# Group norm and depthwise convolutions on eight cores: the order of a load and a store on the sync engine

## The chip, the cores and the metric

The kernel runs on one Trainium2 chip, on all 8 cores. Each core computes its own 48 of the 384 channels and does not talk to the others; they share the chip's memory. The metric is the device time in microseconds of the slowest core, and the median over runs counts. The cores are two dies: cores 0 to 3 and cores 4 to 7.

## The reference

The input x has the shape 32 x 384 x 56 x 56 in float32. It is normalised over groups of 12 channels, goes through five depthwise convolutions that are added up, and x itself is added to the sum:

```python
def _gn(v, G=32, eps=1e-5):
    g = v.reshape(B_, G, C_ // G, H_, W_)
    m = jnp.mean(g, axis=(2, 3, 4), keepdims=True)
    s = jnp.var(g, axis=(2, 3, 4), keepdims=True)
    return ((g - m) / jnp.sqrt(s + eps)).reshape(v.shape)

bias = (b77 + b53 + b35)[None, :, None, None]
out = dwconv(x, w77, 3, 3) + dwconv(x, w53, 2, 1) + dwconv(x, w35, 1, 2) \
    + dwconv(dwconv(x, w7w, 0, 3), w7h, 3, 0) + dwconv(dwconv(x, w5w, 0, 2), w5h, 2, 0) + bias
# the layer: x = x + conv(_gn(x))
```

## The kernel before, in words

**Tiling.** A core has 4 groups of 12 channels. A group is one set of statistics, so nothing of it can be normalised before its whole input has been read. A group is cut into 3 chunks of 4 channels; chunk (g, k) is chunk k of group g. The 128 partitions are 32 images times Q = 4 quarters of the image's 14 rows each, with 3 rows of halo above and below. The input lies in `xin`, which has XRING = 3 slots of one group each: groups 0, 1 and 2 have a slot of their own, and group 3 takes the slot of group 0 (g % 3). The result is added into `xin` in place and stored from there, so a chunk of group 3 can be loaded only when the same chunk of group 0 has been stored.

**The work of one channel.** ScalarE (ACT) and GpSimd (POOL) normalise it into `z`, PE transposes it in 9 tiles and a rest, ACT copies the high half (`xT`) and VectorE (DVE) the low half (`xL`, line 821), and PE multiplies with band matrices made of the taps. The convolution of a channel has two halves h: first h = 1, whose result ACT takes to `y` and POOL adds (line 574), then h = 0 (line 972 with 8 matmuls of 122x140), which DVE adds (line 829). PE waits for DVE's half sum of the channel before, ahead of its own h = 0.

**Statistics.** DVE reads each chunk in 7 pieces (line 776, 21 pieces for a group), between the half sums of the group that is being convolved. A table says how many pieces stand behind each channel. 14 pieces of a group are read one group earlier still (`N_EARLY`): those of chunks (3,0) and (3,1) stand behind channels 3 to 11 of group 1, those of (3,2) behind channels 0 to 2 of group 2. Counted over all groups that is from channel 15, from channel 20 and from channel 24 on. A piece of a chunk waits until the whole chunk has been loaded (`x_loaded`). The first piece of (3,0) stands behind the low part (line 821) that follows the half sum of channel 15, and ahead of the half sum of channel 16.

**SyncE (SP) issues nearly all transfers**, in one program order: first the loads of groups 0 and 1 and of chunks (2,0) and (2,1), with the bands of group 0, and then 12 turns, one for each chunk of each group. A turn (g, k) of the loop `steps` loads the band matrices of chunk (g + 1, k) (lines 335, 350 and 356), stores chunk (g, k) (line 364, four DMAs, one for each quarter of the rows) and loads the chunk that comes 8 further on (line 380, four DMAs). Only the first four turns have such a load: turn (0,0) loads (2,2), turn (0,1) loads (3,0), turn (0,2) loads (3,1) and turn (1,0) loads (3,2). The last three wait on `x_stored` for the store of (0,0), (0,1) and (0,2): in each case the store of the turn before.

Of the kernel before, what the change touches and what calls it, by code (L numbers as in the profile page):

```python
# [4 lines left out]
def bass_groupnorm_dwconv_kernel(nc: bass.Bass, x, weights, out):  # L5
# [9 lines left out]
    GROUPS = C // CG  # L15
    Q = P // B
# [30 lines left out]
    NCH = CG // CHUNK  # L47
# [18 lines left out]
    XRING = 3  # L66
    AHEAD = XRING * NCH - 1
# [41 lines left out]
    with ctx:  # L109
# [3 lines left out]
        def sem(name):  # L113
            return ctx.enter_context(nc.semaphore(name))
# [76 lines left out]
        x_stored = [sem(f"x_stored{k}") for k in range(NCH)]  # L191
# [46 lines left out]
        def wait(eng, semaphore, value):  # L238

            if value > 0:  # L240
                eng.wait_ge(semaphore, value)

        def last_group(g):
            return g == GROUPS - 1
# [6 lines left out]
        def x_rows(q):  # L251

            top = max(0, q * ROWS - PAD)
            return top, min(H, (q + 1) * ROWS + PAD) - top
# [23 lines left out]
        def wait_saved(eng):  # L278

            eng.wait_ge(strip_saved, 32)  # L280
            eng.wait_ge(chan_saved, 16)
            eng.wait_ge(rest_saved, 32)
            eng.wait_ge(bias_saved, 16)
# [54 lines left out]
        def load_band(eng, g, k):  # L338

            if g == 0:  # L340
                load_rows(eng, g, k, 0, IR, 0, ROWS)
            else:
                for r0 in range(0, IR, BAND_ROWS):
                    r1 = r0 + BAND_ROWS
                    load_rows(eng, g, k, r0, r1, max(0, IR - TAPS + 1 - r1), min(ROWS, IR - r0))

        def load_bias(eng, g, k):

            dst = band[KP:KB, k, :, :, :, :].rearrange("p r c a w -> p (r c a w)")
            eng.dma_start(dst, bass.AP(bias_strip.tensor, (g * NCH + k) * RUN,  # L350
                                      [[NB * RUN, 2], [1, RUN]])).then_inc(band_loaded[k], 16)

        def load_rest(eng, g, k):

            dst = rband[0:KR, k, :, :, :].rearrange("p r c w -> p (r c w)")
            eng.dma_start(dst, bass.AP(rest_strip.tensor, (g * NCH + k) * RRECORD,  # L356
                                      [[RLINE, KR], [1, RRUN]])).then_inc(band_loaded[k], 16)

        def store(eng, g, k):

            for q in range(Q):
                dst = bass.AP(out.tensor, (g * CG + k * CHUNK) * H * W + q * PIX,
                              [[C * H * W, B], [H * W, CHUNK], [1, PIX]])
                eng.dma_start(dst, xin[q::Q, g % XRING, k * CHUNK:(k + 1) * CHUNK, HALO:HALO + PIX]).then_inc(x_stored[k], 16)  # L364

        def store_channel(eng, g, i):

            dst = bass.AP(out.tensor, (g * CG + i) * H * W, [[C * H * W, B], [PIX, Q], [1, PIX]])
            eng.dma_start(dst, xin[:, g % XRING, i, HALO:HALO + PIX]).then_inc(x_stored[i // CHUNK], 16)

        @block.sync
        def _(sp):
            def load(g, slot, k, q0=0, q1=Q):

                for q in range(q0, q1):
                    top, rows = x_rows(q)
                    at = (top - (q * ROWS - PAD)) * W
                    src = bass.AP(x.tensor, (g * CG + k * CHUNK) * H * W + top * W,
                                  [[C * H * W, B], [H * W, CHUNK], [1, rows * W]])
                    sp.dma_start(xin[q::Q, slot, k * CHUNK:(k + 1) * CHUNK, at:at + rows * W],  # L380
                                 src).then_inc(x_loaded[slot][k], 16)

            def load_own(i):

                sp.dma_start(xin[:, 0, i, HALO:HALO + PIX],
                             bass.AP(x.tensor, i * H * W, [[C * H * W, B], [PIX, Q], [1, PIX]])).then_inc(own_loaded[i], 16)

            def load_bands(k):

                load_band(sp, 0, k)  # L390
                load_bias(sp, 0, k)
                load_rest(sp, 0, k)

            for i in range(CG):
                load_own(i)

            sp.wait_ge(chcol_ready, 1)
            sp.dma_start(bass.AP(chan_dram.tensor, 0, [[CHUNK, NB], [1, CHUNK]]), chcol[:, :]).then_inc(chan_saved, 16)
            sp.wait_ge(slots_zeroed, 2)
            load(1, 1, 0, 0, Q_FIRST)  # L400
            wait_saved(sp)
            load_bands(0)
            sp.dma_start(chan[:, :], bass.AP(chan_dram.tensor, 0, [[0, P], [1, C]])).then_inc(chan_loaded, 16)

            for e in range(NCH, AHEAD):
                if e == 2 * NCH:
                    sp.wait_ge(slots_zeroed, 4)
                load(e // NCH, e // NCH, e % NCH, Q_FIRST if e == NCH else 0)
                if e - NCH + 1 < NCH:
                    load_bands(e - NCH + 1)  # L410

            def steps(g):
                for k in range(NCH):
                    if not last_group(g):
                        wait(sp, half_done[0], g * CG + (k + 1) * CHUNK)
                        load_band(sp, g + 1, k)
                        load_bias(sp, g + 1, k)
                        load_rest(sp, g + 1, k)

                    if last_group(g) and k == NCH - 1:  # L420
                        for i in range(k * CHUNK, CG - 1):
                            sp.wait_ge(sum_done, g * CG + i + 1)
                            store_channel(sp, g, i)
                        continue
                    wait(sp, sum_done, g * CG + (k + 1) * CHUNK)
                    store(sp, g, k)

                    ahead = k + AHEAD
                    g2, k2 = g + ahead // NCH, ahead % NCH
                    if g2 < GROUPS:  # L430

                        before = g if k else g - 1
                        wait(sp, x_stored[(k - 1) % NCH], (before + 1) * (16 * Q))
                        load(g2, g2 % XRING, k2)

            for g in range(GROUPS):
                steps(g)
            for k in range(NCH):
                last = CHUNK if k == NCH - 1 else Q
                sp.wait_ge(x_stored[k], ((GROUPS - 1) * Q + last) * 16)  # L440
# [642 lines left out]
```

## Time and profile before

| what | value |
|---|---|
| median of 3 runs | 197.29 us (196.21 to 198.31) |
| profiled execution, whole | 195.42 us |
| its span, slowest core (core 1) | 193.6 us |
| spans of the cores | 188.1 to 193.6 us |
| PE busy, core 1 | 166.9 us, 86% |
| DVE busy, core 1 | 149.8 us, 77% |
| DMA, core 1 | 47.63 MB, mean 246 GB/s |
| queue of SP and its share of 16 engines | 46.69 MB, 76.5% |

A span runs from the first to the last instruction of a core; the time of an execution holds some 1.8 us more. Times in the trace are counted from the start of the core's span. PE is TensorE, DVE is VectorE, ACT is ScalarE, POOL is GpSimd, and SPq is the sequencer of SyncE, which issues the DMAs: the length of such a row is the time of issuing, and the landing is given apart from it.

### The profile page before, as it was taken

What the parts mean: (1) busy time and instruction counts of PE and PEld (TensorE: products, weight loads), DVE (VectorE), ACT (ScalarE), POOL (GpSimd) and SP (SyncE); (2) the same over time, 40 slices, a digit from 0 to 9 for tenths busy, and PEclk for the clock granted to TensorE, in tenths of its full rate; (3) what the DMA queues carried; (4) which work ended last, traced back from release to release, by engine and by line L of the source; (5) the groups of instructions that cost most, each with busy time, mean ns of one, the idle gap of its engine ahead of it and who ended that gap; (6) DMA issues with size and microseconds to landing.
All of it is one profiled execution on the core that took longest, in us unless ns stands there. A gap on an engine that the chain in (4) does not pass through costs nothing.

```text
span 193.6 us, 5050 instructions; the slowest of 8 cores (188.1 to 193.6 us)
## 1 busy us (share of the span) xinstructions
PE 166.9 (86%) x1938; PEld 156.6 (81%) x1938; DVE 149.8 (77%) x251; ACT 144.3 (75%) x185; POOL 131.7 (68%) x174
## 2 busy tenths in 40 slices
PE   0197978795997989998489999999999999999991
PEld 0134677694996879998389999999999999999991
DVE  5787666984999999998197889999775665755752
ACT  7362199797295599998347898997989989899630
POOL 7897059480663789786174888696778978867441
PEclk9999999999699999999958999999999999999997
DMA  5999959999999999998899999882904619071385
GB/s 154 244 303 312 202 176 295 307 276 317 347 281 337 348 300 297 289 245 311 251 263 319 227 288 331 314 267 89 354 4 162 231 31 349 14 292 45 128 326 213
DMA packets 17445, 47.63 MB, mean 246 GB/s; under 512 B 2168, under 2 KB 4701, under 8 KB 17422
## 3 DMA queue, kind: packets, MB, share of 16 engines
q1 hardware_dynamic: 17166, 46.69, 76.5%
q10 hardware_dynamic: 256, 0.63, 0.8%
q8 instruction: 15, 0.25, 0.6%
q14 instruction: 8, 0.07, 0.1%
HBM read 27.84 MB, written 19.47 MB: 244 GB/s over the span
## 4 chain that ended last, share of the span: by engine, by line
PE 44%; SPq 28%; DMA 16%; DVE 5%; issue 2%; ACT 2%; ACTq 1%; DVEq 0%
PE cps L972 19%; PE tps L939 14%; DMA xin<-in_x_dram 13%; SPq L380 11%; PE cps L985 9%; SPq L364 7%; SPq L335 5%; DMA bias_strip<-bstrip 3%; SPq L356 2%; SPq L350 1%; DVE xL L821 1%; DVE xin L829 1%; DVE bns L776 1%; ACT bstrip L696 1%; ACT rstrip L688 1%
## 5 line engine op out<-in xcount | busy, mean ns | idle before, releaser
L972 PE MATMUL cps<-band,xT 122*128 122x168 f16 (+1 forms) x864 | 78.0, 235 | 8.7 <-DVE xin L829 7.9
L574 POOL TENSOR_TENSOR xin<-xin,y 128x490 f32<-128x490 f32 x47 | 53.5, 1138 | 39.0 <-DVE xin L829 39.0
L645 ACT ACTIVATE xT<-tps 120x1280 f16<-120x1280 f32 x47 | 58.1, 1237 | 22.2 <-PE tps L936 22.2
L972 PEld LDWEIGHTS cps<-band,xT 122*128 122x128 f16 x864 | 63.8, 98 | 10.4 <-DVE xin L829 8.8
L821 DVE TENSOR_TENSOR xL<-tps,xT 120x1152 f16<-120x1152 f32 x47 | 63.4, 1349 | 1.8 <-ACT xT L645 1.8
L939 PE MATMUL tps<-ident,z 128*120 128x128 f32 x432 | 56.7, 278 | 2.1 <-ACT z L637 1.2
L939 PEld LDWEIGHTS tps<-ident,z 128*120 128x120 f32 x432 | 48.2, 140 | 3.6 <-issue 3.1
L637 ACT ACTIVATE z<-xin,norm 128x720 f32<-128x720 f32 x48 | 47.7, 995 | 2.1 <-DVE norm L815 1.9
L985 PE MATMUL cps<-band,xL 122*128 122x168 f16 (+1 forms) x432 | 46.6, 235 | 0.0
L829 DVE SCALAR_TENSOR_TENSOR xin<-cps,chan,xin 128x378 f32<-128x378 f32 (+1 forms) x49 | 29.8, 607 | 21.5 <-PE cps L985 21.1
L776 DVE BATCH_NORM_STATS2 bns<-xin 128x6 f32<-128x448 f32 x63 | 35.6, 613 | 7.8 <-DMA xin<-in_x_dram 7.8
L985 PEld LDWEIGHTS cps<-band,xL 122*128 122x128 f16 x432 | 33.0, 99 | 0.2 <-DVE xL L888 0.2
L660 ACT ACTIVATE y<-cps,chan 128x490 f32<-128x490 f32 x47 | 31.3, 667 | 2.1 <-PE cps L985 2.1
L521 POOL TENSOR_SCALAR z<-xin,norm 128x360 f32<-128x360 f32 x48 | 30.9, 644 | 2.2 <-ACT xin L708 1.5
L504 POOL TENSOR_SCALAR xin<-xin,inside,norm 128x672 f32<-128x672 f32 (+1 forms) x22 | 19.3, 878 | 0.1
L1012 PE MATMUL tps<-xin,neighbour 128*128 128x504 f32 x16 | 10.1, 765 | 10.4 <-DMA xin<-in_x_dram 10.3
L1012 PEld LDWEIGHTS tps<-xin,neighbour 128*128 128x128 f32 x16 | 3.5, 246 | 15.5 <-issue 15.5
L783 DVE BATCH_NORM_STATS2 bns<-xin 128x6 f32<-128x392 f32 x24 | 12.5, 557 | 3.5 <-DMA xin<-in_x_dram 3.1
L936 PE MATMUL tps<-ident,zr 128*120 128x128 f16 x48 | 10.5, 223 | 1.3 <-POOL zr L536 1.3
L536 POOL TENSOR_TENSOR zr<-zf,zr 128x160 f16<-128x160 f32 x12 | 5.9, 490 | 8.3 <-ACT zr L652 8.2
L976 PE MATMUL cps<-rband,xT 120*128 120x112 f16 x48 | 10.3, 215 | 0.0
L936 PEld LDWEIGHTS tps<-ident,zr 128*120 128x120 f16 x48 | 6.4, 135 | 1.7 <-POOL zr L536 1.5
(82 smaller groups left out, 81.7 us busy)
## 6 DMA issues: line engine op xcount, KB each, us to landing
out_dram<-xin SPq DMA_DIRECT2D x47, 392.0 KB, 5.2
xin<-in_x_dram SPq DMA_DIRECT2D x18, 560.0 KB, 11.4
xin<-in_x_dram SPq DMA_DIRECT2D x18, 476.0 KB, 12.4
xin<-in_x_dram SPq DMA_DIRECT2D x12, 392.0 KB, 8.9
rband<-rest_strip SPq DMA_DIRECT2D x12, 105.0 KB
band<-taps_strip SPq DMA_DIRECT2D x18, 56.2 KB
band<-taps_strip SPq DMA_DIRECT2D x3, 315.0 KB
band<-taps_strip SPq DMA_DIRECT2D x18, 28.1 KB
```

What stands on the lines that cost most here:

```text
L380: sp.dma_start(xin[q::Q, slot, k * CHUNK:(k + 1) * CHUNK, at:at + rows * W], src).then_inc(x_loaded[slot][k], 16)
L521: nc.gpsimd.tensor_scalar(z_tiles(n, NT_ACT, NT), x_tiles(g % XRING, i, NT_ACT, NT), norm[:, g % XRING, 0:1], norm[:, g % XRING, 1:2], ALU ...
L574: nc.gpsimd.tensor_tensor(xs, xs, y[:, i % 2, :].rearrange("p (r w) -> p r w", w=WIDTHS[1]), ALU.add).then_inc(sum_done, 1)
L637: nc.scalar.activation(z_tiles(n, 0, NT_ACT), x_tiles(g % XRING, i, 0, NT_ACT), ACT.Identity, bias=norm[:, g % XRING, 1:2], scale=norm[:, ...
L645: nc.scalar.activation(xT[0:KP, i % 3, :], tps[0:KP, i % 2, 0:(NT + 1) * P], ACT.Copy).then_inc(hi_ready, 1)
L660: nc.scalar.activation(y[:, i % 2, :].rearrange("p (r w) -> p r w", w=WIDTHS[1]), c_half(1), ACT.Identity, scale=chan[:, n:n + 1]).then_in ...
L776: return nc.vector.bn_stats(bns[:, s, :], xin[:, g % XRING, k * CHUNK:(k + 1) * CHUNK, at:at + STAT])
L821: nc.vector.tensor_tensor(xL[0:KP, i % 3, :], tps[0:KP, i % 2, 0:NT * P], xT[0:KP, i % 3, 0:NT * P], ALU.subtract).then_inc(lo_ready, 1)
L829: nc.vector.scalar_tensor_tensor(out=xs, in0=c_half(h), scalar=chan[:, n:n + 1], in1=xs, op0=ALU.mult, op1=ALU.add).then_inc(half_added, 1)
L939: return nc.tensor.transpose(tps[0:KP, i % 2, t * P:(t + 1) * P], z[:, i % 2, t * KP:(t + 1) * KP], ident[:, :])
L972: nc.tensor.matmul(dst[:, :, col:col + cols], xT[0:KB, i % 3, t * P:(t + 1) * P], mats[part][:, :, off:off + cols], start=(t, part) == (sp ...
L985: last = nc.tensor.matmul(dst[:, :, col:col + cols], xL[0:KB, i % 3, t * P:(t + 1) * P], mats[0][:, :, off:off + cols], start=False, stop= ...
```

## The change

In each turn the block that loads the chunk 8 further on moves from behind the store to ahead of it, with its wait on `x_stored`. It now stands behind the bands and ahead of the wait for the sums (`sum_done`) and of the store.

```diff
@@ in steps(g), for k in range(NCH): @@
                         load_bias(sp, g + 1, k)
                         load_rest(sp, g + 1, k)
 
+                    ahead = k + AHEAD
+                    g2, k2 = g + ahead // NCH, ahead % NCH
+                    if g2 < GROUPS:
+
+                        before = g if k else g - 1
+                        wait(sp, x_stored[(k - 1) % NCH], (before + 1) * (16 * Q))
+                        load(g2, g2 % XRING, k2)
+
                     if last_group(g) and k == NCH - 1:
...
                     wait(sp, sum_done, g * CG + (k + 1) * CHUNK)
                     store(sp, g, k)
-
-                    ahead = k + AHEAD
-                    g2, k2 = g + ahead // NCH, ahead % NCH
-                    if g2 < GROUPS:
-
-                        before = g if k else g - 1
-                        wait(sp, x_stored[(k - 1) % NCH], (before + 1) * (16 * Q))
-                        load(g2, g2 % XRING, k2)
```

On SP, turn (0,1) reads as follows before the change, from the bands of chunk (1,1) on; `out_dram<-xin` is the store of (0,1) and `xin<-in_x_dram` the load of (3,0):

```order
L335 DMA band<-taps_strip 30x1x480 [waits half_done0]
L335 DMA band<-taps_strip 30x1x960 x2
L335 DMA band<-taps_strip 30x1x480
L350 DMA band<-bias_strip 2x1344
L356 DMA rband<-rest_strip 120x448
L364 DMA out_dram<-xin 32x4x784 [waits sum_done]
L364 DMA out_dram<-xin 32x4x784 x3
L380 DMA xin<-in_x_dram 32x4x952 [waits x_stored0]
L380 DMA xin<-in_x_dram 32x4x1120 x2
L380 DMA xin<-in_x_dram 32x4x952
```

The same turn with the change:

```order
L335 DMA band<-taps_strip 30x1x480 [waits half_done0]
L335 DMA band<-taps_strip 30x1x960 x2
L335 DMA band<-taps_strip 30x1x480
L350 DMA band<-bias_strip 2x1344
L356 DMA rband<-rest_strip 120x448
L380 DMA xin<-in_x_dram 32x4x952 [waits x_stored0]
L380 DMA xin<-in_x_dram 32x4x1120 x2
L380 DMA xin<-in_x_dram 32x4x952
L364 DMA out_dram<-xin 32x4x784 [waits sum_done]
L364 DMA out_dram<-xin 32x4x784 x3
```

The four DMAs of the load, with the wait for the landing of store (0,0), stand ahead of the four of the store. Turns (0,2) and (1,0) change in the same way, with waits on `x_stored1` and `x_stored2`. In turn (0,0) load (2,2) moves too, and has no wait:

```order
@@ -31,8 +31,8 @@
 L350 DMA band<-bias_strip 2x1344
 L356 DMA rband<-rest_strip 120x448
-L364 DMA out_dram<-xin 32x4x784 x4
 L380 DMA xin<-in_x_dram 32x4x952
 L380 DMA xin<-in_x_dram 32x4x1120 x2
 L380 DMA xin<-in_x_dram 32x4x952
+L364 DMA out_dram<-xin 32x4x784 x4
```

The rows of PE, DVE, ACT and POOL are the same in both kernels.

## Rows read from the trace of the kernel before

**Rows 1.** The cores: span, mean granted TensorE clock.

```profile
core 1: 193.6 us, clock 0.968
core 3: 188.6 us, clock 0.990
core 7: 190.9 us, clock 0.978
```

**Rows 2.** The page, 40 slices of 4.84 us of core 1, in tenths.

```profile
PEclk9999999999699999999958999999999999999997
DMA  5999959999999999998899999882904619071385
GB/s 154 244 303 312 202 176 295 307 276 317 347 281 337 348 300 297 289 245 311 251 263 319 227 288 331 314 267 89 354 4 162 231 31 349 14 292 45 128 326 213
```

**Rows 3.** Timeline of PE, core 1: start, length, idle before; channels 16, 17, 18.

```profile
90.29 0.73 PE L972 MATMUL cps<-band,xT 122*128 122x140 f16 x8 [0.35 <-DVE xin L829]
97.43 1.25 PE L972 MATMUL cps<-band,xT 122*128 122x140 f16 x8 [3.45 <-DVE xin L829]
103.00 0.72 PE L972 MATMUL cps<-band,xT 122*128 122x140 f16 x8
```

**Rows 4.** The same of core 3: channels 16, 17, 18, 25 and 28.

```profile
89.62 0.73 PE L972 MATMUL cps<-band,xT 122*128 122x140 f16 x8 [0.35 <-DVE xin L829]
93.15 0.72 PE L972 MATMUL cps<-band,xT 122*128 122x140 f16 x8
96.14 0.72 PE L972 MATMUL cps<-band,xT 122*128 122x140 f16 x8
...
117.05 0.72 PE L972 MATMUL cps<-band,xT 122*128 122x140 f16 x8
...
127.92 0.73 PE L972 MATMUL cps<-band,xT 122*128 122x140 f16 x8 [0.50 <-DVE xin L829]
```

**Rows 5.** Timeline of DVE, core 1: the first piece behind channel 15.

```profile
95.90 0.63 DVE L776 BATCH_NORM_STATS2 bns<-xin 128x6 f32<-128x448 f32 x1 [4.41 <-DMA xin<-in_x_dram]
```

**Rows 6.** First to last issue, and landing, core 1: store (0,1), load (3,0).

```profile
L364 SPq DMA_DIRECT2D out_dram<-xin x4: 1662/1893/2381, 67.4 to 73.0; - x4
DMA to landing us min/median/max: 10.2/10.6/17.8
L380 SPq DMA_DIRECT2D xin<-in_x_dram x4: 609/647/1703, 75.4 to 77.4; - x4
DMA to landing us min/median/max: 8.7/11.4/18.4
```

**Rows 7.** Likewise: (2,2) and (3,2) of core 1, (2,2) of core 2.

```profile
L380 SPq DMA_DIRECT2D xin<-in_x_dram x4: 645/646/726, 60.4 to 62.5; - x4
DMA to landing us min/median/max: 10.3/13.0/16.1
L380 SPq DMA_DIRECT2D xin<-in_x_dram x4: 598/739/1044, 104.9 to 107.5; - x4
DMA to landing us min/median/max: 9.6/11.4/13.6
L380 SPq DMA_DIRECT2D xin<-in_x_dram x4: 605/654/2818, 61.7 to 63.7; - x4
DMA to landing us min/median/max: 8.9/11.6/17.3
```

**Rows 8.** The page's DMA issues: sizes, median to landing.

```profile
xin<-in_x_dram SPq DMA_DIRECT2D x18, 560.0 KB, 11.4
xin<-in_x_dram SPq DMA_DIRECT2D x18, 476.0 KB, 12.4
...
out_dram<-xin ACTq DMA_DIRECT2D x1, 392.0 KB, 2.8
```

**Rows 9.** Timeline of DVE, core 3: the first piece behind channel 24.

```profile
119.02 1.15 DVE L776 BATCH_NORM_STATS2 bns<-xin 128x6 f32<-128x448 f32 x2 [2.04 <-DMA xin<-in_x_dram]
```

**Rows 10.** Timeline of PE, core 7: channel 16.

```profile
93.78 0.73 PE L972 MATMUL cps<-band,xT 122*128 122x140 f16 x8 [0.35 <-DVE xin L829]
```

## The prediction

> **What bounds the kernel now.** I read the views in this order. The table of the cores first, because the time is that of the slowest one: core 1 ends at 193.6 us, core 3 at 188.6, core 7 at 190.9 [rows 1]. All run the same instructions on the same shapes, so what separates them are stalls. Then the slices of the page [rows 2]: slice 0 is the first; PEclk, the granted clock, is 9 or more in most and 5 in slice 20 (96.8 to 101.6 us), and the DMA engines stay at 8 to 9 from slice 6 to slice 26 (130.7 us). So the transfers keep up only just over two thirds of the span.
>
> Next PE's own times. One channel is one step of the loop, and the second of its two halves starts 2.99 us after that of the channel before when nothing is late: on core 3 it starts at 93.15 for channel 17 and at 96.14 for channel 18 [rows 4]. (Channels are counted 0 to 47 over the four groups.) On core 1 channels 16, 17 and 18 start at 90.29, 97.43 and 103.00 [rows 3]: 12.71 us for two channels, against 96.14 - 89.62 = 6.52 on core 3. So core 1 loses **6.19 us** here, and the mark at 97.43 says that 3.45 of it was PE idle behind DVE L829; the rest is work at the lower of the two clocks, 1.2 GHz: the same 8 matmuls take 1.25 us there and 0.73 before it.
>
> What DVE waited for stands in its timeline [rows 5]: it asks for a piece of group 3's statistics at 95.90 - 4.41 = 91.49 and sits there until 95.90. DVE runs in order, so the next half sum and the next low part are queued behind that wait, and PE waits for them. The data are chunk (3,0), whose four DMAs SP issues from 75.4 to 77.4; the last takes 18.4 us to land, at 95.8. In front of it the DMA engines had the store of chunk (0,1), issued from 67.4 on [rows 6].
>
> **The change part by part.** Four loads move: (2,2), (3,0), (3,1), (3,2), each of four DMAs (two of 560 KB and two of 476 KB, 2072 KB) ahead of the four DMAs (4 x 392, 1568 KB) [rows 8] of the store of the same turn. No DMA is added or dropped, and PE, DVE, ACT and POOL keep their programs. The loads no longer stand behind the wait for the POOL sums, but that gives nothing: SP comes to each of these stores later than their sums. The one other wait moves too: load (3,0) waits until store (0,0) has landed, (3,1) for (0,1), (3,2) for (0,2). Before, another store had been issued in between and the wait had been over; now it comes straight behind the bands, with the newest store still under way, and behind it SP holds the store of that turn and the bands of the next.
>
> (a) *Load (2,2) and store (0,0) change places.* Together they are the same bytes in the same stretch, so the pair ends where it ended: now the store lands last, at about the time at which the load did, 62.5 + 16.1 = **78.6 us** on core 1 [rows 7]. Load (2,2) itself lands earlier; nobody waits for it in either order. Cost nothing, as group 2's last pieces are read only from channel 12 on.
>
> (b) *Load (3,0).* It is held until 78.6, so it is issued 3.2 us *later* than the 75.4 of before [rows 6], but into queues that hold only one chunk's bands. Its own time: 2072 KB are 2.12 MB, at the 300 GB/s that the busy slices show [rows 2] 7.1 us, and the part that does not scale. For that the nearest row is the single store of 392 KB at the very end, 2.8 us from issue to landing [rows 8], of which 0.40 MB at 300 GB/s are 1.3, so 1.5; and about 0.65 for the first issue. That is 9.3 us, and landing at **87.9**. DVE asks at 91.5 [rows 5]. The wait of 4.41 us goes, with 3.6 us in hand. Bounds: 5.0 from the step between the last landings of store (0,1) and load (3,0) in full queues (73.0 + 17.8 = 90.8, then 95.8 [rows 6]), and 18.4 as now; the low one gives 83.6, the high one 97.0. I take 9.3, since the queues are nearly empty.
>
> (c) *The period of a turn.* (2,2) had landed at 78.6 and (3,2) at 107.5 + 13.6 = 121.1 [rows 7]: three turns in 42.5, or 14.2 us each, in full queues. Now each turn holds its load until the store before has landed. That adds the 1.5 us of (b) and an issue, 0.65, and gives back what the bands, queued behind the store, keep the engines busy in that gap, 0.29 MB by their shapes or 1 us. I take 14.2 + 2.15 - 1 = **15.3 us**, nearest to the mean of three turns that is measured. Bounds: 13.2, if the slowest engine alone sets the landing and catches up in the gap; 14.2 + 2.8 = 17.0, if nothing covers the gap and the whole of the isolated store's time is added.
>
> On this term a rule speaks against the change. The trace has 10.2 to 17.8 us for a store in full queues and 2.8 for one alone [rows 6, 8], and none where the issuing queue waits for the one it issued last. The Trainium skill, "DMA: Bandwidth & Descriptors", sections "Rules for kernel authors" and "Anatomy of one DMA", advises to issue early and to wait on the semaphore late, because a DMA has a fixed part of about 2.0 us, most of it the receipt of the write. By its figure in place of the 1.5, an estimate, the period would be 15.8 us and (3,2) would come 1.5 us later than below.
>
> (d) *Loads (3,1) and (3,2).* They land at 78.6 + 15.3 + 9.3 = 103.2 and at 78.6 + 30.6 + 9.3 = **118.5**. Who asks when: core 3 had no wait at channel 16 and shows the undisturbed pace. It asks for (3,2) at 119.02 - 2.04 = 116.98 [rows 9], 27.36 us behind its channel 16. On core 1, at the undisturbed pace, that is 90.29 + 27.36 = 117.65. (3,1) is asked for four channels earlier, at 105.7. So (3,1) is in time by 2.5 us and (3,2) **late by 0.9**. On core 2, whose load (2,2) lands at 63.7 + 17.3 = 81.0 [rows 7], (3,2) lands at 120.9; if it asks as core 1 does, that is 3.3 us late.
>
> What is late next is thus the same kind of wait at channel 24. Its price is in core 3's rows: a wait of 2.04 us made channels 25 to 28 take 127.92 - 117.05 = 10.87, where three undisturbed ones take 3 x 2.99 = 8.97: 1.9 us, 0.93 for each us waited [rows 4, 9].
>
> (e) *The later stores.* Nothing but SP's last wait and the slots needs them; the DMA row falls to 2 and 0 from 130.7 us on, so the queues then run empty [rows 2]. The bands of (2,0) and (2,1) stand behind the held loads, at about 101 and 116, and are used from channels 24 and 28 on, which core 3's pace puts at 90.2 + 8 x 2.99 = 114 and at 126. Nothing.
>
> **The sum.** Core 3 without its own loss would end at 188.6 - 1.9 = 186.7. Core 1 is 90.29 - 89.62 = 0.7 behind it at channel 16 and ends at 187.4 + 0.9 x 0.93 = 188.2; core 2, taken like core 1, at 187.4 + 3.3 x 0.93 = 190.5. But core 7 starts channel 16 at 93.78, 4.16 behind core 3 [rows 10], ahead of anything that the change can shorten; it had no wait at channel 16 of more than 0.35 us and gains nothing: it stays at 190.9 and becomes **the slowest core**. The gain is 193.6 - 190.9 = 2.7 us. The profiled execution took 195.42 in all, 1.8 more than its span, and the median of the runs, 197.29, is 1.9 above it. I set the gain against the median: 197.29 - 2.7 = **194.6 us**, 1.4% less.
>
> **The rivals.** A measurement of this kernel tells about 1% (2 us) from no change; I count by that.
>
> *A, forecast, 0.41:* as above, 194.6. For it: the 3.6 us in hand in (b), and that only the late core limits. Against: the margin in (d) is thin.
>
> *B, larger gain, 0.12:* in the median run no core starts late, and the late load is what separates the cores. Then the slowest is one between cores 1 and 2 of the sum, 188.2 to 190.5, and with the waits at channel 24 below the forecast 188.5: 5.1 less, so 192.2. For it: the runs lie 0.8 to 2.9 above the profiled one, room for longer waits at channel 16. Against: core 7's lateness stems from the start, which every run has.
>
> *C, no change, 0.34:* the wait moves whole from channel 16 to channel 24. With a period of 15.7 to 16.4 core 2's (3,2) lands at 121.7 to 123.1, 4.1 to 5.4 us late, and the clock falls again as in slice 20 [rows 2]: as large a loss as today's, where 4.41 us waited cost 6.19 [rows 3, 5]. Time 196.5 to 198.5, at the middle 197.3. Against: the late core has 4 us more time.
>
> The rule of "DMA: Bandwidth & Descriptors" in the Trainium skill leads to this case.
>
> *C, further,* includes the case that the slowest core of most runs is late from the start by more than core 7.
>
> *D, slower, 0.13:* serialisation on SP. At the upper bound of 17.0 (3,2) lands on core 2 at 81.0 + 34.0 + 9.3 = 124.3, 6.7 us late; at 0.93 per us and 1.8 for the clock (6.19 less 4.41) that is 8.0 us on 187.4, so 195.4, and about 1.5 more if the bands behind the same wait also come late: 196.9 against 193.6, so 200.6. It decides from a period of about 16.4 on.
>
> That the change does nothing, since (3,0) is held anyhow, falls under C: it would show (3,0) landing at 93 or later.
>
> **How the numbers follow.** Faster by over 1% needs 195.3 or less: B and nearly all of A, 0.50. Slower by over 1% is D and the tail of C, 0.13. The rest, 0.37, is within 1%. The range goes from B with a little more (191.8) to the middle of C's upper half (198.4) and leaves out D. The forecast's own range is 193.3 to 195.6.
>
> **What would show it.** In the timeline of SP: the load of (3,0) starts at 77 to 81, right behind the landing of store (0,0), and the four loads stand about 15 us apart. In DVE's: no wait near 91; at channel 24 (about 117) a wait of 0 to 3 us. In the slices: PEclk without the 5 in slice 20, DMA with short dips near 78, 93 and 108. In the cores' table: the cores 1 and 2 fall to 188 to 190, and a core late from the start is slowest. It would be wrong if (3,0) landed after 91.5, if the loads stood over 16 us apart, or if the slowest core were one with a long wait at channel 24.

## The result: slower by 0.6 to 1.5%, the wait has moved from channel 16 to channel 24

The changed kernel takes **198.82 us** (median of 4 runs, 198.16 to 199.64) against 196.75 us for the kernel before (median of 4, 194.57 to 198.31); the ratio is 1.0147, 95% interval 1.0093 to 1.0200. The forecast was 194.6, and its range ended at 198.4. In a later series the ratio was 1.0062 (1.0014 to 1.0111). So it is slower in both comparisons, by something like 0.6 to 1.5%. The profiled execution took 198.16 us in all. Some executions are slow (the cores of one die take over 1% longer at a lower clock, or the whole lies over 1.5% above the fastest of its kernel), and ratios are formed of the fast ones alone while medians are over all, so that the two differ a little; the traced executions of the kernel before and of runs 4 and 10 were slow by this rule.

The table of the cores after the change (span, granted clock):

```profile
core 1: 189.1 us, clock 0.995
core 2: 196.4 us, clock 0.974
...
core 6: 191.7 us, clock 0.982
core 7: 186.5 us, clock 0.997
```

The slowest is core 2, not a core that was late from the start: core 7, the one that the forecast rested on, ends first. The answers to [rows 2], the granted clock and the DMA share in 40 slices of 4.91 us, core 2:

```profile
PEclk9999999999699999999999999759999999999999
DMA  5999969999999983499569939999874718171285
```

The drop of the clock has gone from slice 20 to slices 25 and 26 (122.8 to 132.6 us), and the DMA row, 8 to 9 before from slice 6 to 26, has dips: 8, 3 and 4 in slices 14 to 16, 5 and 6 in slices 19 and 20, 3 in slice 23. Those are the three holds. SP's queue on core 2 (start, length of issuing; L380 are the loads (2,2), (3,0), (3,1), (3,2)) shows them:

```profile
57.40 5.04 SPq L380 DMA_DIRECT2D xin<-in_x_dram  x4
62.49 3.30 SPq L364 DMA_DIRECT2D out_dram<-xin  x4
...
79.42 2.66 SPq L380 DMA_DIRECT2D xin<-in_x_dram  x4
82.13 2.80 SPq L364 DMA_DIRECT2D out_dram<-xin  x4
...
96.76 3.56 SPq L380 DMA_DIRECT2D xin<-in_x_dram  x4
...
114.05 3.02 SPq L380 DMA_DIRECT2D xin<-in_x_dram  x4
```

The list of SP's waits on that core gives the reason (total, times, longest):

```profile
SPq L380 <- DMA out_dram<-xin: 20.3, 3, 7.4
```

SP stands 20.3 us before three loads, waiting for the landing of a store (16.5 to 21.0 us on the eight cores); the kernel before has no such row on any core. The loads of group 3 are 17.3 us apart. The last one lands late (first to last issue, then min/median/max to landing, load (3,2)):

```profile
L380 SPq DMA_DIRECT2D xin<-in_x_dram x4: 599/662/967, 114.0 to 116.1; - x4
DMA to landing us min/median/max: 5.6/7.6/10.4
```

That is 116.1 + 10.4 = 126.5. DVE, which had asked for it at 119.6, shows the answer to [rows 5] and [rows 9]: no DMA wait near 91 any more, a short one at channel 20 and a long one at channel 24:

```profile
108.46 1.15 DVE L776 BATCH_NORM_STATS2 bns<-xin 128x6 f32<-128x448 f32 x2 [1.72 <-DMA xin<-in_x_dram]
126.57 1.15 DVE L776 BATCH_NORM_STATS2 bns<-xin 128x6 f32<-128x448 f32 x2 [6.96 <-DMA xin<-in_x_dram]
```

And PE, the answer to [rows 3], for channels 25, 26 and 27 of core 2:

```profile
119.68 0.72 PE L972 MATMUL cps<-band,xT 122*128 122x140 f16 x8
128.29 1.26 PE L972 MATMUL cps<-band,xT 122*128 122x140 f16 x8 [5.45 <-DVE xin L829]
133.08 0.72 PE L972 MATMUL cps<-band,xT 122*128 122x140 f16 x8
```

Two channels take 13.40 us instead of 5.98: 7.4 us lost, more than the 6.19 that core 1 had lost at channel 16. Again the 8 matmuls behind the idle time take 1.26 us, the lower clock.

**Where the period comes from.** A period is here the time from the issue of one load of group 3 to that of the next. The two periods of core 1 in the kernel before, (3,0) to (3,1) and on to (3,2) (stretch, length, busy time and number of instructions of PE, PEld, DVE, ACT and POOL, clock, DMA share, GB/s; PEld is PE's loading of weights):

```profile
75.40:92.60 17.20, 16.69 (x207) 16.25 (x205) 16.02 (x25) 14.91 (x18) 13.59 (x17) 1.00 0.91 294
92.60:104.90 12.30, 8.85 (x80) 8.65 (x79) 7.91 (x18) 6.03 (x8) 4.41 (x8) 0.72 0.94 263
```

and the same two of core 2 with the change:

```profile
79.40:96.80 17.40, 16.88 (x209) 16.45 (x207) 17.29 (x31) 15.09 (x20) 13.15 (x18) 1.00 0.84 230
96.80:114.05 17.25, 16.69 (x214) 16.32 (x212) 15.08 (x24) 15.23 (x19) 13.88 (x18) 1.00 0.79 236
```

Length by (1 - share) is the idle time of the DMA engines: 1.5 and 0.7 us before, 2.8 and 3.6 us after. The cores differ, so the table takes the mean of both periods over all eight, each from issue to issue, and the landings of the first and the last load of group 3 (earliest to latest core). Runs 5 to 9 are told below; each row is one traced execution.

| kernel | ratio | period, us | DMA idle in a period, us | (3,0) landed | (3,2) landed |
|---|---|---|---|---|---|
| before | 1 | 14.2 | 0.6 | 89.3 to 95.8 | 117.8 to 121.1 |
| changed | 1.0147 | 16.0 | 3.1 | 86.2 to 91.4 | 115.9 to 126.5 |
| changed, run 1 | 1.0062 | 16.4 | 3.5 | 87.6 to 91.9 | 118.0 to 128.6 |
| run 5, quarters | 0.9791 | 14.5 | 1.0 | 86.8 to 91.6 | 117.7 to 122.6 |
| run 6, quarters in the old order | 1.0036 | 14.0 | 0.2 | 90.8 to 94.7 | 117.4 to 124.9 |
| run 7, hold in the old order | 1.0377 | 16.2 | 4.3 | 91.9 to 97.9 | 122.9 to 130.3 |
| run 8, half a store ahead | 0.9824 | 14.8 | 1.5 | 89.9 to 93.0 | 117.6 to 123.2 |
| run 9, bands late | 1.0232 | 16.7 | 4.5 | 88.5 to 91.7 | 119.1 to 125.8 |

So the change gains at (3,0) and loses at (3,2), and what it adds is idle time of the DMA engines: 2.5 us in a period, of which 1.8 us remain in its length. One hold close up, the same view of core 2 in steps of 2 us around 96.8:

```profile
92.00:94.00 2.00, 1.83 (x21) 1.66 (x21) 1.97 (x7) 0.64 (x2) 1.74 (x4) 1.00 1.01 167
94.00:96.00 2.00, 2.00 (x30) 2.00 (x28) 2.00 (x3) 2.00 (x4) 1.53 (x2) 1.00 0.66 160
96.00:98.00 2.00, 2.00 (x28) 2.00 (x27) 2.00 (x4) 2.00 (x3) 1.90 (x4) 1.00 0.29 77
98.00:100.00 2.00, 2.00 (x27) 2.00 (x25) 1.93 (x9) 1.71 (x4) 0.81 (x3) 1.00 0.63 183
100.00:102.00 2.00, 2.00 (x30) 2.00 (x28) 2.00 (x3) 2.00 (x3) 2.00 (x3) 1.00 0.68 112
102.00:104.00 2.00, 2.00 (x28) 2.00 (x27) 2.00 (x4) 1.69 (x2) 1.83 (x3) 1.00 0.74 197
104.00:106.00 2.00, 2.00 (x27) 2.00 (x25) 1.62 (x3) 1.81 (x4) 1.84 (x3) 1.00 0.92 315
```

The share falls *before* the store has landed (0.66 from 94 on), and it is not back soon after the load's first issue at 96.76: it stays at 0.63 to 0.74 until 104. The trace says why it falls early. Each DMA lands in sixteen parts, each of which raises its semaphore by one, so the landing of a store is 64 steps (that is the 16 * Q of the wait). For this store on core 2 they come from 89.8 to 96.7 us. With a semaphore for each DMA (run 5) one sees a single DMA: the first of store (0,0) on its core 2, issued at 65.04, has thirteen steps from 70.4 to 73.1 and the last three at 77.7 and 77.8. The wait lasts until the last step, and in the meantime the share falls to 0.29. The forecast had taken the gap from a store landing alone.

### The profile page after: what moved, and what is told of

The parts are those of the page before. It is cut to its first block, busy times and chain, and to the rows that moved or that the text cites. A ratio compares the mean times of both kernels' runs of the same rounds, so it can differ in the third digit from the quotient of the medians.

```text
span 196.4 us, 5050 instructions; the slowest of 8 cores (186.5 to 196.4 us)
## 1 busy us (share of the span) xinstructions
PE 165.8 (84%) x1938; PEld 155.8 (79%) x1938; DVE 149.3 (76%) x251; ACT 144.0 (73%) x185; POOL 132.1 (67%) x174
## 4 chain that ended last, share of the span: by engine, by line
PE 46%; DMA 25%; SPq 15%; DVE 9%; issue 2%; ACT 1%; POOL 1%; DVEq 0%; POOLq 0%; ACTq 0%
PE cps L972 19%; PE tps L939 15%; DMA xin<-in_x_dram 13%; PE cps L985 10%; DMA chan_dram<-chcol 6%; SPq L380 6%; DMA out_dram<-xin 5%; SPq L385 4%; DVE bns L776 4%; DVE xL L821 3%; DVE xin L829 2%; SPq L335 1%; SPq L356 1%; SPq L364 1%; SPq L350 1%
## 5 line engine op out<-in xcount | busy, mean ns | idle before, releaser
L1012 PE MATMUL tps<-xin,neighbour 128*128 128x504 f32 x16 | 9.5, 722 | 11.2 <-DMA xin<-in_x_dram 11.2
L783 DVE BATCH_NORM_STATS2 bns<-xin 128x6 f32<-128x392 f32 x24 | 12.7, 559 | 2.5 <-DMA xin<-in_x_dram 2.4
L976 PE MATMUL cps<-rband,xT 120*128 120x112 f16 x48 | 10.3, 215 | 0.0
L619 ACT ACTIVATE xin<-tps 128x504 f32<-128x504 f32 x4 | 2.1, 588 | 7.8 <-PE tps L1012 7.8
## 6 DMA issues: line engine op xcount, KB each, us to landing
xin<-in_x_dram SPq DMA_DIRECT2D x18, 476.0 KB, 10.2
```

## The experiments

Two theories stand against mine in the runs. Mine (G): the hold is what costs, since each load now waits for the store that was issued last. Rival O: the order of loads and stores in the queues costs, hold or not. Rival N: the kernels differ by how late their cores start. Every ratio is against the kernel before on the same chip; its medians there were 199.23 us (runs 2 to 5), 198.87 us (runs 1 and 8 to 10) and 196.97 us (runs 6 and 7), so only ratios can be set side by side, and a time in an expectation is to be read against 196.75.

**1. The changed kernel again.** No edit.

> The changed kernel unaltered, timed beside the others on one chip. Theory G (the hold): 1.0 to 2.0% above the kernel before, with DVE waits at channel 24 on most cores and none at channel 16. Rival N (the cores differ only by how late they start): within 0.7% of the kernel before.

Measured: 1.0062 (1.0014 to 1.0111), less than G's lower end of 1.0%. On no core a wait at channel 16, on six a DVE wait at channel 24, up to 7.66 us on core 1. The interval excludes no change only barely. N alone would fit its size, but not the place of the waits.

**2. Only load (3,0) ahead.**

```diff
-                    if g2 < GROUPS:
+                    if g2 < GROUPS and (g2, k2) == (3, 0):
...
                     store(sp, g, k)
+                    if g2 < GROUPS and (g2, k2) != (3, 0):
+                        wait(sp, x_stored[(k - 1) % NCH], (before + 1) * (16 * Q))
+                        load(g2, g2 % XRING, k2)
```

> Only load (3,0) stands ahead of the store of its turn; (2,2), (3,1) and (3,2) stay behind theirs. Theory G (the hold: each load waits for the landing of the store issued last, the DMA engines run dry meanwhile, and over three turns that makes (3,2) late at channel 24): store (0,0) lands near 72 as in the kernel before, so (3,0) is issued at 72 and lands by 85, no DVE wait at channel 16; only one short hold, so (3,2) lands at 117 to 120 and channel 24 waits 0 to 2.5 us. Span of the slowest core 190 to 192, time 193 to 195, faster than both kernels. Rival O (loads ahead of stores are bad by their order in the queues, the hold does not matter): 196.5 or more. Rival N (the two kernels differ by how late cores start, not by the loads): 196.7 as before.

Measured: 0.9899 (0.9841 to 0.9957), faster. One exchange of the four helps, so that "loads ahead of stores are bad" (O) does not hold. No core waits at channel 16. The ratio lies inside what I expected (193 to 195 against 196.75 is 0.981 to 0.991), but (3,2) is a miss: I expected it at 117 to 120, and it landed at 123.5 to 124.8. SP's queue on core 0 has

```profile
73.50 3.12 SPq L380 DMA_DIRECT2D xin<-in_x_dram  x4
...
96.46 2.64 SPq L380 DMA_DIRECT2D xin<-in_x_dram  x4
```

23 us between (3,0) and (3,1), since the latter has two stores ahead of it now. Channel 24 then waits 1.3 to 4.6 us, on core 0 the most, and channel 20 waits 0.4 to 2.5 us on six cores:

```profile
124.34 1.15 DVE L784 BATCH_NORM_STATS2 bns<-xin 128x6 f32<-128x448 f32 x2 [4.56 <-DMA xin<-in_x_dram]
```

**3. Only (3,1) and (3,2) ahead**, the same edit with those two named.

> Loads (3,1) and (3,2) stand ahead of their stores, (2,2) and (3,0) behind them as in the kernel before. Theory G: (3,0) lands near 95 as before and channel 16 waits 1 to 5 us; (3,1) is held to 91, (3,2) to about 107, and lands at 117 to 120, which a core that lost time at channel 16 does not wait for: 195.5 to 198, like the kernel before. Rival O: two of the four exchanges, so half of the loss of the changed kernel on top of the wait at channel 16: 198 to 200.

Measured: 0.9936 (0.9894 to 0.9978). Channel 16 waits 1.5 to 6.3 us on seven cores, channel 24 on none. Against O, as G has it; slightly better than G's "like the kernel before".

**4. Only (2,2) ahead**, likewise.

> Only load (2,2) stands ahead of store (0,0). Theory G: store (0,0) lands near 78 instead of 72, so load (3,0), still behind store (0,1), is held 2 to 4 us longer and lands at 96 to 99: channel 16 waits 5 to 8 us on the worst cores, 197.5 to 200 us. If this exchange costs nothing, as the prediction had it for its own landing: 196 to 197.5.

Measured: 0.9994 (0.9946 to 1.0042). Its time is that of "costs nothing". Of my reasoning only the hold was right: load (3,0) is issued at 80.4 to 82.5 instead of 73.0 to 77.4, held 4.6 to 6.9 us. But it landed at 92.0 to 95.7, against 89.3 to 95.8 in the kernel before and 96 to 99 as I expected, and the wait at channel 16 did not grow to 5 to 8 us; it is 1.4 to 2.4 on five cores. At channel 24 all eight wait, 0.5 to 5.6 us; but the traced execution took 201.76 us, the longest of the ten, so these waits are likely larger than those behind the ratio.

**5. A semaphore for each quarter of the rows**, with all four loads ahead. The load of quarter q writes only the partitions that the store of quarter q reads.

```diff
-        x_stored = [sem(f"x_stored{k}") for k in range(NCH)]
+        x_stored = [[sem(f"x_stored{k}_{q}") for q in range(Q)] for k in range(NCH)]
...
-                        wait(sp, x_stored[(k - 1) % NCH], (before + 1) * (16 * Q))
-                        load(g2, g2 % XRING, k2)
+                        for q in range(Q):
+                            wait(sp, x_stored[(k - 1) % NCH][q], (before + 1) * 16)
+                            load(g2, g2 % XRING, k2, q, q + 1)
```

> All four loads ahead of the stores as in the changed kernel, same DMAs in the same program order, but a semaphore for each quarter of the rows: the load of quarter q waits only for the store of quarter q of the turn before. Theory G: in core 2 of the changed kernel the first quarter of a store lands some 4 to 5 us before the last, so the hold shrinks by that much; the loads stand 14 to 15 us apart instead of 16 to 17, (3,0) in time, channel 24 waits 0 to 2 us, 193 to 195.5 us. Rival O: the order of the DMAs is that of the changed kernel, so 198 to 199.5. Rival N: 198.8 as well.

Measured: **0.9791** (0.9741 to 0.9841), 194.66 us against 199.23. The DMAs and their order are those of the changed kernel; only the hold is finer. On core 2 SP has the loads of group 3 11.9 and 13.5 us apart, the shortest of the eight cores; the mean of all is 14.5, as expected, against 16.0 and 16.4 in the changed kernel:

```profile
77.86 3.53 SPq L380 DMA_DIRECT2D xin<-in_x_dram  x4
...
89.73 4.48 SPq L380 DMA_DIRECT2D xin<-in_x_dram  x4
...
103.23 6.94 SPq L380 DMA_DIRECT2D xin<-in_x_dram  x4
```

The same view as above, for these two periods, has DMA shares of 0.91 and 0.92 where core 2 of the changed kernel has 0.84 and 0.79:

```profile
77.90:89.70 11.80, 11.80 (x150) 11.74 (x151) 11.80 (x18) 10.99 (x14) 9.87 (x13) 1.00 0.91 313
89.70:103.20 13.50, 12.99 (x162) 12.62 (x160) 13.32 (x27) 11.53 (x16) 10.51 (x14) 1.00 0.92 268
```

No core waits at channel 16, one waits 1.72 us at channel 24. O and N both fall here. SP itself still stands 11.9 to 18.7 us before the loads, not much less than the 16.5 to 21.0 of the changed kernel, but in pieces between which it issues: what has gone is the idle time of the DMA engines (1.0 us in a period against 3.1). So it is the dry queues that cost, and not the standing of SP.

**6. The control: quarters in the old order.** The same semaphores, the block back behind the store.

> A control: the kernel before, its DMAs in their old order, with a semaphore for each quarter of the rows. There the wait for the store of the turn before is over when SP comes to it, so Theory G expects nothing: within 0.7% of the kernel before. If the quarters help by themselves, their gain of 2% shows here too.

Measured: 1.0036 (0.9994 to 1.0078). The finer semaphores give nothing where nothing is held. This trace, in which all transfers have the order of the kernel before, also has waits at both places: 1.1 to 3.3 us at channel 16 on four cores, 0.2 to 3.8 us at channel 24 on five. So the old order is not free of late loads at channel 24 either.

**7. The hold without the change of order.**

```diff
                         before = g if k else g - 1
+                        if (g2, k2) != (2, 2):
+                            wait(sp, x_stored[k], (g + 1) * (16 * Q))
                         wait(sp, x_stored[(k - 1) % NCH], (before + 1) * (16 * Q))
```

> The kernel before, its DMAs in their old order (store, then load), with one wait more: each of the three loads of group 3 is also held until the store of its own turn has landed. Theory G (the hold is what costs): the queues run dry three times, without even bands to do; (3,0) is issued after store (0,1) has landed, at 80 to 88, and lands at 90 to 98, so channel 16 waits 0 to 6 us, the loads stand 15 to 18 us apart, (3,2) lands at 120 to 130 and channel 24 waits 3 to 8 us: 1 to 4% above the kernel before, although no DMA has changed its place. Rival O (the order is what costs): within 0.7% of the kernel before.

Measured: 1.0377 (1.0324 to 1.0431). Not one DMA has changed its place. The view by stretches, core 1, has the idle time, and DVE's timeline its effect at channels 16 and 24:

```profile
86.00:104.00 18.00, 16.93 (x207) 16.19 (x206) 16.64 (x32) 14.92 (x19) 12.24 (x16) 1.00 0.73 228
104.00:122.00 18.00, 16.93 (x214) 16.38 (x212) 15.76 (x22) 15.09 (x19) 15.46 (x19) 1.00 0.69 229
```

```profile
96.49 0.63 DVE L778 BATCH_NORM_STATS2 bns<-xin 128x6 f32<-128x448 f32 x1 [1.18 <-DMA xin<-in_x_dram]
...
130.30 1.15 DVE L778 BATCH_NORM_STATS2 bns<-xin 128x6 f32<-128x448 f32 x2 [6.29 <-DMA xin<-in_x_dram]
```

This and run 5 show it from both sides: a hold alone makes a loss, and the order without most of the idle time makes a gain. This hold is harder than that of the changed kernel (SP stands 18.9 to 24.3 us, the DMA engines are idle for 4.3 us in a period), and (3,0) lands no earlier than in the kernel before, so the 3.8% are not the price of the hold in the changed kernel.

**8. Half of the store ahead of the hold**, with the coarse semaphores: something to do in the gap.

```diff
+                        if before >= 0:
+                            wait(sp, sum_done, g * CG + (k + 1) * CHUNK)
+                            store(sp, g, k, 0, Q // 2)
+                            stored = Q // 2
                         wait(sp, x_stored[(k - 1) % NCH], (before + 1) * (16 * Q))
                         load(g2, g2 % XRING, k2)
...
-                    store(sp, g, k)
+                    store(sp, g, k, stored)
```

> The changed kernel with its coarse semaphores, but two of the four DMAs of the store are issued ahead of the hold, the load behind it and then the other two. Theory G: the engines have 0.8 MB, some 2.7 us, to do in the gap, so their busy share between two loads is 0.9 or more against 0.79 to 0.87 and the loads stand 14 to 16 us apart instead of 16 to 17; (3,0) lands 2 to 3 us later than in the changed kernel and is just in time. 0.5% below to 0.7% above the kernel before. Rival O: like the changed kernel, 1 to 2% above.

Measured: 0.9824 (0.9757 to 0.9890), better than I expected. The two periods of core 1, which was the slowest:

```profile
80.10:95.40 15.30, 14.79 (x187) 14.36 (x186) 15.19 (x26) 13.00 (x18) 11.18 (x14) 1.00 0.90 257
95.40:110.80 15.40, 15.39 (x197) 15.21 (x195) 13.93 (x24) 14.61 (x19) 12.53 (x17) 1.00 0.91 256
```

Share 0.90 and 0.91, as foreseen (0.85 to 0.93 on all cores); (3,0) comes just in time or up to 1.5 us late, and channel 24 waits at most 4.5 us.

**9. The bands behind the load**: the cover of the hold taken away.

```diff
-                    if not last_group(g):
-                        wait(sp, half_done[0], g * CG + (k + 1) * CHUNK)
-                        load_band(sp, g + 1, k)
-                        load_bias(sp, g + 1, k)
-                        load_rest(sp, g + 1, k)
-
                     ahead = k + AHEAD
...
                         load(g2, g2 % XRING, k2)
 
+                    if not last_group(g):
+                        wait(sp, half_done[0], g * CG + (k + 1) * CHUNK)
+                        load_band(sp, g + 1, k)
+                        load_bias(sp, g + 1, k)
+                        load_rest(sp, g + 1, k)
```

> The changed kernel, but in each turn the bands of the next group stand behind the load instead of ahead of it, so that nothing covers the hold. The prediction put this cover at 1 us for a turn. If that is right, the three loads of group 3 stand 1 us further apart each and (3,2) lands about 2 us later: 1% above the changed kernel. If the gap comes from the engines finishing a store at different times, the bands cover little of it and the time is within 0.5% of the changed kernel.

Measured: 1.0232 (1.0165 to 1.0299), 1.7% above the changed kernel, but not for the reason given. The loads are 16.7 us apart in the mean of the cores, against 16.0 and 16.4 in the two traces of the changed kernel. So the cover by the bands is worth 0.3 to 0.7 us of a period, and that would not be 1.7%. In idle time of the DMA engines it is worth more, 4.5 us in a period against 3.1 and 3.5: 1.0 to 1.4 us, about what the prediction took off. DVE waits for no load at either channel. It is PE that waits, for the bands themselves, at channels 20 and 24 (timeline of PE, core 2, start of the half h = 1):

```profile
109.63 1.53 PE L972 MATMUL cps<-band,xT 122*128 122x168 f16 x10 [3.79 <-DMA rband<-rest_strip]
125.52 0.88 PE L972 MATMUL cps<-band,xT 122*128 122x168 f16 x10 [2.21 <-DMA rband<-rest_strip]
```

PE waits for bands on every core, 4.8 to 9.1 us in all, on four of them at channel 16 as well. So when the bands are held too, they are the next thing to come late; I put most of this loss down to them, which no further run tests.

**10. The best of both**: quarters, with (2,2) behind its store as before and the three loads of group 3 ahead (the edit is against run 5).

```diff
-                    if g2 < GROUPS:
+                    if g2 < GROUPS and (g2, k2) != (2, 2):
...
                     store(sp, g, k)
+                    if (g2, k2) == (2, 2):
+                        load(g2, g2 % XRING, k2)
```

> A semaphore for each quarter of the rows, the three loads of group 3 ahead of the stores, and load (2,2) behind store (0,0) as before the change. Theory G: store (0,0) lands near 72, so (3,0) begins some 5 us earlier than with load (2,2) ahead, and all later loads with it: no wait at channels 16 and 24 on any core, 2 to 3% below the kernel before, up to 1% below the version with quarters and all four loads ahead. Rival O (what counts is the order, not the hold): as the changed kernel less what load (2,2) costs, 0 to 1.5% above the kernel before.

Measured: **0.9761** (0.9681 to 0.9841), 194.66 us against 198.87. Of the waits only 0.41 us at channel 24 on one core is left. The ratio rests on three executions, and the run is not told apart from run 5: the intervals overlap nearly whole. What now separates the cores (189.7 to 193.2 us) is ahead of the change: waits of 2.6 to 3.4 us for group 2's data near 58 us on four cores.

## Why the prediction was wrong

**(a) (2,2) and store (0,0): landing right, "cost nothing" not settled.** The store landed at 78.1 us on core 1, against 78.6. Nobody waited for (2,2). But because (3,0) is held for this store, the exchange moves the start of the whole chain: with all four loads ahead (3,0) is issued at 77.0 to 80.7, and with (2,2) behind its store, in run 2, at 73.2 to 76.5. As a time no price was found: the exchange alone is 0.9994 (run 4), and runs 5 and 10, which differ in it, are not told apart.

**(b) (3,0): right.** It was issued at 78.1 and landed at 88.4 on core 1 (forecast 78.6 and 87.9); the wait at channel 16 is gone on all cores. Its own time was 10.3 us there against 9.3, and 9.2 to 12.7 us on the eight cores. So the landing of the lone store of [rows 8], scaled by the bytes, was a fair but low estimate.

**(c) The period of a turn: the step that failed.** Forecast 15.3 us; measured 14.6 to 17.3 by core, 16.0 as the mean, and 17.3 on the core that sets the time, beyond the upper bound of 17.0. The mechanism had been named; the term that was too small is the gap. It was put at 1.5 + 0.65 = 2.15 us from a store landing alone, less 1 us for the bands. By the idle time of the DMA engines the bands give back 1.0 to 1.4 us (run 9), so that term was about right, but without their cover a period has 4.5 us idle against 0.6 in the kernel before: the gap is 3.9 us and not 2.15. Not all of it is lost, since the transfers themselves took less time between the holds (length by share fell from 13.6 to 12.9 us): the period grew by 1.8 us in the mean (2.2 in run 1), where 1.15 had been forecast, and by 3.1 on core 2, counted from the forecast's 14.2. What the estimate left out is that the parts of a store in full queues land apart. On core 2

```profile
L364 SPq DMA_DIRECT2D out_dram<-xin x4: 627/669/708, 82.1 to 84.3; - x4
DMA to landing us min/median/max: 9.3/11.6/12.5
```

a quarter of store (0,1) was in at 91.4 and the last part at 96.8, and [rows 6] had said so beforehand with 10.2 to 17.8. A wait for the whole store lasts until its last part, while the share of the DMA engines already falls. The rule of the Trainium skill, "DMA: Bandwidth & Descriptors", section "Rules for kernel authors", to wait on the semaphore late, pointed the right way. The section "Anatomy of one DMA" there gives about 2.0 us as the fixed part of a DMA issued by GpSimd; the DMAs here are issued by SP, and the idle time that the hold adds is larger, 2.5 us in a period with the bands as cover and 3.9 us without.

**(d) (3,1) and (3,2): missed in consequence.** (3,2) landed at 126.5 on core 2, forecast 120.9. Of the 5.6 us, 2 x 2.0 are the period and 3.1 the load itself, which took 12.4 instead of 9.3 us; the start was 1.6 us earlier than forecast (79.4 against 81.0). On core 1 (3,2) landed at 119.5 (forecast 118.5), and DVE waited 1.64 us for it. The price of a wait held: 6.96 us waited cost 7.4, and 0.93 for each would be 6.5; the rest is likely work at the lower clock, as the 1.26 us of the 8 matmuls show.

**The sum: wrong in its choice of the slowest core.** It took core 7's lateness in one execution as if it belonged to the core. In the profiled execution after the change core 7 was first, at 186.5. A core that starts late was there (core 6, channel 16 at 94.53) and ended at 191.7, near the forecast's 190.9, but core 2 with its long wait went past it.

**The rivals.** D, at 0.13, is what happened: its period of 17.0, its core 2, 124.3 for (3,2) and a span of 196.9, against 17.3, core 2, 126.5 and 196.4. Part of this closeness is luck. The late bands, for which it added 1.5 us, did not come, and without them it has 195.4; (3,2) came 2.2 us later than in D, but core 2 also asked 2.0 us later, at 119.6 and not 117.65, so that the wait was 6.96 us where D had 6.7. As a time it gave 200.6, since it was set against a median of 197.29, and 198.82 came. The point from which it decides, a period of 16.4, lies just above the measured mean of the cores, and that the slowest of eight cores decides, not the mean, was the argument for giving it more. The prediction also counted D and the tail of C together as 0.13, which is D alone.

## What to carry to other kernels

A load moved ahead of a store on the same queue is not only earlier in order: look at what it waits for. If that is the landing of the store issued last, the issuing engine stands, the DMA queues run dry once for each such turn, and the delays add up until the last load is late, even where the first comes earlier than before. Either wait by pieces, so that each piece's load waits only for the store that frees its own memory, or issue some of the next work ahead of the wait: here that turned a loss of 0.6 to 1.5% into a gain of about 2%. And when a kernel's time is that of the slowest of eight cores, work out the bounds for the worst core, and do not count on the lateness of one core in one execution.

## What the runs showed of the hardware

I had not expected how far apart the parts of one store land, 9.3 to 12.5 us after issue on core 2 and 10.2 to 17.8 in [rows 6], nor how long the DMA engines stay idle around a hold: the share was 0.66, 0.29, 0.63 in the 6 us around the issue at 96.76. A few parts come last and set the landing. Of the 64 steps of load (3,0) on core 1 of the kernel before, 48 were in at 88.8 us, 60 at 92.8 and the last at 95.8, which is when DVE's wait ended; in the changed kernel these are 86.7, 87.7 and 88.4. So the load behind the hold not only had little in front of it, its parts also landed closer together. Issued 2.0 to 6.0 us later than in the kernel before, (3,0) landed 0.4 to 7.6 us earlier, on all eight cores; which part of this is the free queue and which the closer landing is not separated. And the kernel before had medians of 196.75 and 196.97 us in two series and 199.23 and 198.87 in two others: over 1% between series, as much as the effect studied.
